# Reading the transposed x of a tile with one DMA of 2 MB instead of two of 1 MB

**Trace summary.** How to read it: one execution, slowest core, us unless ns; L and a number is a source line. 1 busy time by engine, 2 the same in 40 slices (tenths; PEclk the granted TensorE clock), 3 DMA queues, 4 the chain that set the end, 5 groups by cost and what they waited for, 6 DMA issues and landing times.

```text
span 1669.3 us, 25743 instructions; the slowest of 8 cores (1655.9 to 1669.3 us)
## 1 busy us (share of the span) xinstructions
PE 1607.6 (96%) x7676; PEld 745.2 (45%) x7676; DVE 1125.0 (67%) x1763; ACT 867.0 (52%) x1509; POOL 335.1 (20%) x286
## 2 busy tenths in 40 slices
PE   4879999999999899999999999999999999999996
PEld 2334444444444544444444444444444444444453
DVE  5856667777556756768577586765768567685783
ACT  3523122212105456657667576665757567575664
POOL 1423333333463022020210202012020220202000
PEclk9999999999999999999999999999999999999998
DMA  9785466654859324142432424234232442424212
GB/s 240 196 151 152 93 123 178 121 156 136 91 74 192 58 33 125 36 131 50 133 89 69 133 51 127 61 104 133 51 121 43 129 129 38 131 45 127 82 46 101
DMA packets 123384, 178.68 MB, mean 107 GB/s; under 512 B 81008, under 2 KB 81008, under 8 KB 123248
## 3 DMA queue, kind: packets, MB, share of 16 engines
q1 hardware_dynamic: 101280, 134.52, 26.1%
q0 software_dynamic: 13712, 42.47, 17.5%
q10 hardware_dynamic: 8256, 0.03, 0.4%
HBM read 168.58 MB, written 33.59 MB: 121 GB/s over the span
## 4 chain that ended last, share of the span: by engine, by line
PE 90%; DMA 3%; DVE 2%; issue 2%; ACT 2%; DVEq 0%; SPq 0%; ACTq 0%
PE PS L316 38%; PE PS L440 12%; PE PS L347 12%; PE PS L593 12%; PE PS L333 11%; PE PS L447 2%; DMA RX<-x 1%; PE PS L585 1%; DMA RST<-wkT 1%; DMA RT<-RKB 1%; DVE bst L680 1%; DVE RV L980 0%; ACT junk L1121 0%; ACT junk L1242 0%; PE PS L306 0%
## 5 line engine op out<-in xcount | busy, mean ns | idle before, releaser
L333 PE MATMUL PS<-RW,RT 128*128 128x512 bf16 x1024 | 243.0, 382 | 0.1
L316 PE MATMUL PS<-RST,RV 128*128 128x512 bf16 x1024 | 223.6, 379 | 1.6 <-DVE RV L980 1.6
L316 PE MATMUL PS<-RWC,RW 128*128 128x512 bf16 x1024 | 223.8, 379 | 0.7 <-DVE RYF L929 0.7
L898 DVE TENSOR_TENSOR RYF<-PS,boB 128x1024 f32<-128x1024 f32 x64 | 78.4, 1224 | 212.5 <-PE PS L316 210.8
L316 PE MATMUL PS<-RWO,RT 128*128 128x512 bf16 x1008 | 220.2, 379 | 0.0
L593 PE MATMUL PS<-RV,RST 128*128 128x512 bf16 x896 | 211.7, 379 | 0.0
L440 PE MATMUL PS<-RT,RWQ 128*128 128x512 bf16 x960 | 210.8, 379 | 0.9 <-DVE RV L749 0.9
L1374 POOL TENSOR_TENSOR RKA<-RKA,RYF 128x512 f32<-128x512 f32 x128 | 148.4, 1159 | 276.7 <-DVE RYF L734 275.1
L1389 POOL TENSOR_TENSOR RT<-RT,rB 128x1024 bf16<-128x1024 bf16 x60 | 126.5, 2132 | 336.2 <-DVE RYF L951 281.9
L316 PEld LDWEIGHTS PS<-RST,RV 128*128 128x128 bf16 x1024 | 100.1, 98 | 122.3 <-issue 2.0
L333 PEld LDWEIGHTS PS<-RW,RT 128*128 128x128 bf16 x1024 | 100.5, 99 | 121.3 <-issue 4.4
(11 more groups left out here) (132 smaller groups left out, 2048.4 us busy)
## 6 DMA issues: line engine op xcount, KB each, us to landing
RX<-x SPq DMA_DIRECT2D x128, 512.0 KB, 7.2
out<-RYF SPq DMA_DIRECT2D x64, 512.0 KB, 5.7
RT<-xt POOLq DMA_DIRECT2D x62, 512.0 KB, 8.0
RST<-wkT SPq DMA_DIRECT2D x8, 512.0 KB, 16.9
rB<-rsd SPq DMA_DIRECT2D x16, 256.0 KB, 3.1
boB<-wo SPq DMA_DIRECT2D x5, 512.0 KB, 3.5
boB<-wqT SPq DMA_DIRECT2D x4, 512.0 KB, 3.7
RWO<-wqT SPq DMA_DIRECT2D x4, 512.0 KB, 14.1
```

Of the source, the lines that this page charges most:

```text
L316: ins = pe.matmul(p[:, half * 512:(half + 1) * 512], lhs(kd), rhs(kd, half), start=(kd == 0), stop=(kd == NCH - 1))
L333: ins = pe.matmul(p, XT[j % 3][:, kd, i * 128:(i + 1) * 128], WP[:, kd, sl], start=(kd == 0), stop=(kd == NCH - 1))
L898: v.tensor_tensor(YF[:, s % 2, :], pair(s % 2), boB[:, :], OP.add).then_inc(sem["ye"], 1)
```

**Old kernel.**

| | us |
|---|---|
| median of 3 runs (1667.71 to 1668.08) | 1667.78 |
| profiled execution, its own time | 1670.83 |
| profiled execution, span of its slowest core (core 3) | 1669.3 |
| spans of the 8 cores | 1655.9 to 1669.3 |
| TensorE busy on core 3 | 1607.6 (96%) |
| VectorE busy | 1125.0 (67%) |
| ScalarE busy | 867.0 (52%) |
| GpSimd busy | 335.1 (20%) |

**Computes.**

```python
def reference(...):
    # linear attention with 16 heads, on a layernorm of x
    qp = relu(heads(ln(x), Wq, bq) @ rw) + EPS
    kp = relu(heads(ln(x), Wk, bk) @ rw) + EPS
    kv = einsum('bhsf,bhsd->bhfd', kp, v)
    out = einsum('bhsf,bhfd->bhsd', qp, kv) / (einsum('bhsf,bhf->bhs', qp, kp.sum(2)) + EPS)
    x = x + ln(out @ Wo + bo)
    # feed-forward with a token shift
    h = ln(x); h_prev = shift(h)
    r = sigmoid((mu_r*h + (1-mu_r)*h_prev) @ W_r.T)
    k = square(relu((mu_k*h + (1-mu_k)*h_prev) @ W_k.T))
    return x + ln(r * (k @ W_v.T))
```

**Change tried.** Each load of a transposed tile is one DMA over all 8 feature chunks, 16 KB of float32 a partition, in place of two over 4 chunks each, 8 KB a partition. Every wait on a load's semaphore counts 16 a load where it counted 32. Bytes, buffers, and the points at which the loads are issued stay.

```diff
@@ tensor, k_a
                 if i == 0:
-                    pe.wait_ge(sem["xt%d" % (j % 3)], 32 * (j // 3 + 1))
+                    pe.wait_ge(sem["xt%d" % (j % 3)], 16 * (j // 3 + 1))
@@ gpsimd
             def xt_load(j, dst, sm):
-                for half in range(2):
-                    hs = slice(4 * half, 4 * half + 4)
-                    g.dma_start(dst[:, hs, :].rearrange("p c t -> p (c t)"),
-                                xt_h[j, :, 2048 * half:2048 * half + 2048]
-                                ).then_inc(sem[sm], 16)
+                g.dma_start(dst[:, :, :].rearrange("p c t -> p (c t)"),
+                            xt_h[j, :, :]).then_inc(sem[sm], 16)
@@ gpsimd, h1_scale
                         if i == 1:
-                            g.wait_ge(sem["xt0"], 32 * 7)
+                            g.wait_ge(sem["xt0"], 16 * 7)
                         else:
-                            g.wait_ge(sem["xt1"], 32 * (6 + i - (i > 1)))
+                            g.wait_ge(sem["xt1"], 16 * (6 + i - (i > 1)))
```

**After the run.** New time over old: 1.0036, so close to no change.

| | before | after |
|---|---|---|
| median, us | 1668.08 | 1674.34 |
| ratio, 95% interval | | 1.0036 (1.0024 to 1.0047) |
| profiled execution, its own time | 1670.83 | 1673.03 |
| span of its slowest core | 1669.3 (core 3) | 1671.5 (core 0) |
| mean of the 8 cores' spans | 1663.0 | 1667.5 |

The kernel is slower by 0.36%, 6 us. In some executions the cores of one die run at a lower granted clock and the time is longer; the ratios leave these executions out, the medians do not, so a ratio isn't exactly the quotient of the two medians beside it. The profiled executions differ by less than the medians: that of after is the shortest of its five, and that of before took longer than its timed ones, which lie around 1668 us.

A forecast was written before the change was run, and what follows sets the result against it. TensorE was taken to bound the kernel. +0.5 us on each of three DMA waits and -1 us for fewer pieces and completions summed to +0.5 us, so 1668.3 us, with a range of 1663 to 1675 us.

The forecast's parts named there:

- the case that had been given 0.27: The whole kernel comes out slower than before by over 0.2%; chance 0.27.
- the one given 0.48: The whole kernel stays within 0.2% of its time before; chance 0.48.
- the waits in the start: DMA waits before the steady part, among them 18.30 us for a weight and 24.93 us for plain x; +0.5 us each.
- The steady part: From 580 to 1630 us TensorE is busy for 1048.97 of 1050 us; saving some 18 us of GpSimd's time gives 0 us.
- The same bytes are through by then: At the start and passage, transposed x may win a larger share, yet each of three DMA waits grows only 0.5 us.
- The strongest way to the other side: Longer pieces take the engines' turns, each of three DMA waits grows by about a sixth, 9 us in all: 1677 us.
- all three DMA waits: In the start and at the passage between sweeps: 18.30 us for a weight, 24.93 for plain x, 11.73 for a transpose.
- the first wait, for the weights: A DMA wait of 18.30 us for a weight; +0.5 us expected, or about a sixth of its length if slower.
- the third: A DMA wait of 11.73 us for a transpose; +0.5 us expected, or about a sixth of its length if slower.

**Why the time left the forecast's centre.**

The forecast was 1668.3 us, within 0.2% of before as the likeliest case, with a range of 1663 to 1675 us. The kernel took 1674.34 us, ratio 1.0036 (1.0024 to 1.0047): inside the range near its upper end, but in the case that had been given 0.27 and not in the one given 0.48. The step that failed is the size put on the waits in the start.

**The main cause, as far as it is shown, is the doubled length of the pieces (16 KB of float32 a partition for 8), in the two loads of transposed x that are issued at 77 us.** A plain x tile issued 5 us behind them, on another queue, lands in 14.7 us and not 11.4 (mean of the cores), and TensorE stands still for 6.5 us and not 3.2 behind it. On a second chip, with one DMA per tile but the old pieces, the kernel took 1666.30 us beside 1666.62 us for the kernel before; with two DMAs per tile but long pieces 1669.88 us (1.0019, 1.0010 to 1.0027); with the single long DMA in the first sweep alone 1670.23 us (1.0022, 1.0012 to 1.0031). With only those two loads changed, on a third chip, the tile landed in 14.7 us and TensorE waited for 6.6 us, as with all loads changed; the ratio of 1.0023 measured there can't be put down to them, as a later wait on four cores set the time.

Point by point:

- *The steady part gives nothing (right).* TensorE was busy for 1048.97 of 1050 us there before and for 1048.30 after. GpSimd's 32 saved issues bought nothing that shows. The forecast also put 1 us of gain on fewer pieces and completions. No run shows that: GpSimd's queue held 17.5% of the DMA engines before and 17.7% after, and with 512 completions fewer and the old pieces the ratio was 0.9988, but with an interval (0.9959 to 1.0016) too wide to rule 1 us out.
- *The same bytes are through by then, so a wait grows by about 0.5 us (wrong, the step that failed).* The argument holds for the last tile to land while the engines are full, and the forecast had read a wait of 24.93 us for the second x tile. For that kind it was even better: the slowest of the four x tiles took 26.1 us before and 23.8 us after in the mean of the cores. It doesn't hold for the first, small transfer that enters beside the long one. On core 3 after the change that tile was issued at 83.5 us and landed at 99.3 us, and the last of the loads ahead of it landed at 78.6 + 20.6 = 99.2 us, so it shared the engines with them all the way. It landed 3.3 us later in the mean, and TensorE's wait for the fold behind it grew by as much, from 3.2 to 6.5 us.
- *The way from the late tile to TensorE (not seen).* VectorE waits for the x tile in order, and the centring of a weight, which the fold needs, stands behind it. The trace of before had the row, a fold wait of 3.27 us on core 3; what had held up the centring does not enter the forecast.
- *The clock (not in the sum).* After the longer wait TensorE's granted clock falls. Core 3 before and after, in stretches of 4 us shortly behind the fold (us, PE busy with its matmuls, and PEclk as the third figure from the end):

```profile
100.00:104.00 4.00, 4.00 (x24) 1.96 (x23) 0.13 (x1) 3.34 (x4) 0.00 (x0) 1.00 1.08 28
...
112.00:116.00 4.00, 4.00 (x13) 1.53 (x12) 4.00 (x9) 0.00 (x0) 2.19 (x2) 0.61 1.07 214
```

```profile
106.00:110.00 4.00, 4.00 (x12) 1.43 (x11) 1.59 (x5) 2.99 (x4) 0.00 (x0) 0.60 0.86 214
```

  Right behind the fold the same 4 us hold 24 matmuls before and 12 after, at a granted clock of 1.00 and 0.60 of full speed, so mostly at the lower level of 1.2 GHz and not 2.4. But before this core fell to 0.61 too, a little later, after a wait of 5.6 us for VectorE; from 90 to 120 us it had 0.89 in both. It is the cores without that second wait that lose: over all of them the clock between 90 and 115 us was 0.92 in the mean before and 0.86 after, which at full speed is 25 x 0.06 = 1.5 us. On the second chip it was 0.95 and 0.96 with short pieces in the first sweep, 0.87 and 0.89 with long ones.
- *What came back, and why the sum is open.* TensorE's waits of 3.8 to 6.9 us on three cores for VectorE, held up by the second x tile, are gone after the change, 2.0 us in the mean. On the second chip none of the 16 cores traced with long pieces in the first sweep has such a wait and three of the 12 with short ones have (1.2 to 3.9 us), so this gain goes with the long pieces, but its size varies. A wait near 58 us for ScalarE fell as well, from 4.1 to 3.1 us. That is not shown as an effect of the change: on the second chip it is 3.8 to 4.2 us with pieces of either length. Against both stands a term that no other run with long pieces shows: from 30 to 60 us the granted clock was 0.99 before and 0.93 after (0.98 in those runs), another 30 x 0.06 = 1.8 us, of which the cause is open. The first sweep ended 1.7 us later after the change. Up to 480 us TensorE stood still for 33.1 us before and 32.6 us after, so in this pair of traces the growth of the fold wait is made up for by other waits, and what is left over is slower running.
- *The cleaner measure.* Two runs on the second chip differ in the first sweep only by the single long DMA. Up to 480 us TensorE stood still for 30.1 us with two short DMAs and for 33.2 us with the long one; the fold wait was 2.5 and 6.5 us; the first sweep ended at 477.4 and 481.4 us, and the times were 1667.2 and 1670.2 us. With one DMA of short pieces it ended at 477.6 us (1666.3 us), with two of long pieces at 481.0 us (1669.9 us). So the first sweep ends 3.4 to 4.0 us later with long pieces.
- *The strongest way to the other side (right in its mechanism, wrong in its places).* The forecast had the longer pieces take the engines' turns and all three DMA waits grow by a sixth, for 1677 us. The mechanism fits what the runs show. But the first wait, for the weights, didn't grow (22.0 us in the mean before, 21.7 after), and the third isn't shown to.

The Trainium skill, in "DMA: Bandwidth & Descriptors", section "Queues, rings and completion order", has each DMA engine go round its queues and change from one to the next only at the end of a packet. The trace fits that: with the bytes unchanged, transposed x landed sooner (the last of the early loads in 18.5 us for 21.2, mean of the cores) and plain x 3.3 us later. How many pieces a turn holds no run here shows. In the section "Bandwidth" of the same page the Trainium skill advises DMAs of 1 MiB and more, and both forms of the load meet that. They were not alike: one of 2 MB with old pieces was the same as two of 1 MB (0.9988, 0.9959 to 1.0016), and one with long pieces was slower where other queues wanted the engines too (1.0036), so the measurement decides.

Open: the first sweep accounts for about 0.22% of the 0.36%. The passage to the second sweep was 2.8 us longer in the one profiled execution after (from the first matmul of line 361 to the end of TensorE's last wait for VectorE near 575 us, 92.8 and 95.6 us in the mean of the cores), with transposes landing in 14.0 us for 11.0, and with a granted clock between 530 and 580 us of 0.90 for 0.97, which at full speed is 50 x 0.07 = 3.5 us and so could be all of it. But on the second chip the passage took 95.6 us with one DMA of short pieces (four cores) and 94.0 to 94.6 us in the three runs with long pieces in one place or in both; the clock was 0.94 to 0.95 and the transposes took 12.4 to 13.0 us in all four. With the load of the second sweep as before it took 91.1 us on the third chip and 94.3 us on the second, so the passage varies by more than the 2.8 us without that part of the change. With the single DMA in the second sweep alone the ratio was 1.0007 (0.9998 to 1.0016). The two parts together, 1.0029, lie within the interval of the whole, but long pieces in both sweeps, as two DMAs, gave 1.0019 (1.0010 to 1.0027), no more than the first sweep alone. Whether the rest is the passage, the single DMA and the long pieces in concert, or the draw of chips and executions isn't settled.

**What to carry to other kernels.**

When a bulk load shares full DMA engines with small urgent ones, the length of its contiguous pieces can set how much it takes from them; keep the bulk load's pieces no longer than they must be to arrive in time. Shorter is not better without end: with quarter pieces in four DMAs (1.0016, 1.0006 to 1.0026) TensorE waited for transposed x instead. "The same bytes are through by then" speaks for the last transfer of a burst only: price the first one by itself. And when a wait is put down to an in-order engine, ask what stood ahead of the operation that was waited for. Two traces alone can mislead: here they showed a longer passage that the runs with one part changed did not bear out.

**What the hardware showed beyond that.**

- Where TensorE's wait for the fold was 6.5 us and not 2.5 (mean of the cores, second chip), its granted clock between 90 and 115 us was 0.89 and not 0.96: 25 x 0.07 = 1.8 us at full speed, nearly half as much as the growth of the wait itself.
- What 512 completions cost is too small to see: with so many fewer in GpSimd's queue (13712 to 13200 packets) the ratio was 0.9988 (0.9959 to 1.0016).
- The kernel before took 1666.62 us on one chip and 1671.05 us on another, a difference (0.27%) of the size of the effects studied here, so that only ratios on one chip could be compared.
